# Ternary weights made during the convolution, and VectorE's centred input formed in the middle of the feed-forward body

## The diff under test

Three things are changed.

1. The stages `w1` and `w2` are gone. In `ssm`, SP and ScalarE are written out head by head instead of looping. Behind the windows of heads 0 to 11 ScalarE sums the magnitudes of one of twelve 1 MB weight chunks. SP sends the sums through memory so that each partition gets all of them, and VectorE forms both means after head 13 (`scale`), between two loops. Behind the windows of heads 14 to 25 ScalarE makes one ternary chunk in two passes (Identity with scale and large bias, then Sign), and SP stores it to memory as bf16. Several buffers of `tin` and `ssm` move into one region `arena`, which later holds the transposed weights.
2. `tout` now turns `qT` without ScalarE's copy, has four buffers for x in place of two, loads and transposes one ternary chunk behind each of the batches 2 to 13, copies it out on ScalarE alone, and takes the layer norm's moments of batch n-1 behind the additions of batch n. `finish_vector` follows.
3. In `ffn`, u of tile n+2 is formed after product 2 of tile n, its largest magnitude after product 3, and the rest of `front` (one one-column instruction fewer) stays behind `scales`. The last of these, `kappa`, takes two SBUF operands as before.

```diff
 def ssm_attention(...):                                  # SP
+            def weight_in(c, used, value):
+                if value > 0:
+                    sp.wait_ge(used, value)
...
+                sp.dma_start(wf[:, c % 2, :, :], src).then_inc(w_loaded[c % 2], 16)
+            for h in range(H0):
+                strip_in(h)
+                if h < WC:
+                    weight_in(h, sum_done, h - 1)
+                if h == WC:
+                    sp.wait_ge(sum_done, WC)
...
+                if h == WC + 1:
+                    sp.wait_ge(sum_out, 32)
...
+                if TERN_H - 2 <= h < TERN_H - 2 + WC:
+                    c = h - TERN_H + 2
+                    weight_in(c, tern_done, c - 1)
+                if TERN_H < h <= TERN_H + WC:
+                    c = h - TERN_H - 1
+                    sp.wait_ge(tern_done, c + 1)
+                    sp.dma_start(tern[c], wq[:, c % 2, :, :].rearrange("p i d -> p (i d)")).then_inc(tern_out[c % 2], 16)
         @block.scalar
+            def magnitudes(c):
+                act.wait_ge(w_loaded[c % 2], 16 * (c // 2 + 1))
+                nc.scalar.activation(wq[:, c % 2, :, :], wf[:, c % 2, :, :], ACT.Abs, accum_out=sums[:, c:c + 1]).then_inc(sum_done, 1)
+            def ternary(c):
+                act.wait_ge(w_loaded[c % 2], 16 * (WC // 2 + c // 2 + 1))
+                if c == 0:
+                    act.wait_ge(rs_done, 1)
...
+                nc.scalar.activation(w, w, ACT.Identity, scale=rs[:, k:k + 1], bias=up[:, 0:1]).then_inc(rounded, 1)
+                act.wait_ge(rounded, c + 1)
+                nc.scalar.activation(wq[:, c % 2, :, :], w, ACT.Sign, bias=down[:, 0:1]).then_inc(tern_done, 1)
+            for h in range(H0):
+                windows(h)
+                if h < WC:
+                    magnitudes(h)
+                if TERN_H <= h < TERN_H + WC:
+                    ternary(h - TERN_H)
         @block.vector
+            def scale():
+                dve.wait_ge(wide_in, 16)
+                nc.vector.tensor_reduce(tot[:, 0:1], wide[:, 0:W1C * P], AX.X, ALU.add)
+                ch.step(nc.vector.tensor_reduce(tot[:, 1:2], wide[:, W1C * P:WC * P], AX.X, ALU.add))
...
 def transpose_out(...):
+            for n in range(B):                            # SP
+                x_in(n)
+                if n < 2:
+                    w_in(n)
+                if 0 <= n - FIRST - 1 and n - FIRST + 1 < WC:
+                    w_in(n - FIRST + 1)
+            for n in range(B):                            # TensorE
+                batch(n)
+                if 0 <= n - FIRST < WC:
+                    weight(n - FIRST)
+            for n in range(B + 1):                        # VectorE
+                if n < B:
+                    dve.wait_ge(xl[n % XS], 16 * (n // XS + 1))
                     for t in range(CT):
                         dve.wait_ge(t_done, CT * n + t + 1)
+                        nc.vector.tensor_tensor(at(X, CT * n + t), pt[CT * (n % 2) + t][:, :], xin[:, n % XS, t, :], ALU.add).then_inc(x_done, 1)
+                if n > 0:
+                    dve.wait_ge(x_done, CT * n)
+                    norm.tile_stats(dve, CT * (n - 1), n - 1, group=CT)
+            norm.finish_vector(dve)
 def bit_ffn(...):                                         # VectorE
             def body(n, s):
...
                 product(n, s, 2)
+                if ahead:
+                    centred(n + 2, s)
                 gate(n, s, 3)
                 maximum(n, s, 2)
                 product(n, s, 3)
+                if ahead:
+                    largest(n + 2, s)
                 maximum(n, s, 3)
                 scales(n, s)
+                if ahead:
                     front(n + 2, s)
-def ternary_weight(...)
-def layer0_ffn(...)
```

More of the change, by code:

```diff
@@ L29 @@
 ROUND = 1.5 * 2.0 ** 23
+F1, F2 = 2 * 4 * L, 4 * L
+QB = 127.0
 class Chain:
@@ L274, in _, with strip_in @@
         def _(sp):
[L276 to L281, removed]
+            def strip_in(h):
+                sp.wait_ge(strip_free, h + 1)
+                src = kpad[h:h + 1, 1:1 + L]
+                src = bass.AP(tensor=src.tensor, offset=src.offset, ap=[[1, P], [1, L]])
+                sp.dma_start(strip[:, h % 2, :], src).then_inc(sl[h % 2], 16)
@@ L283, in _, with windows @@
+            for slot in range(2):
+                sp.wait_ge(tern_out[slot], 16 * WC // 2)
         @block.scalar
         def _(act):
[L285 to L291, removed]
+            def windows(h):
+                for src, dst, free, done in ((cT, kw, kw_free, kw_done), (qT, qw, qw_free, qw_done)):
+                    act.wait_ge(free, h + 1)
+                    nc.scalar.copy(dst[:, h % 2, :, 0:HD0], head(src, h)).then_inc(done, 1)
+                    nc.scalar.copy(dst[:, h % 2, :, HD0:WRAP], head(src, h)[:, :, 0:WRAP - HD0]).then_inc(done, 1)
@@ L432, in _, with x_in @@
         def _(sp):
[L433 to L437, removed]
+            def x_in(n):
+                if n >= XS:
+                    sp.wait_ge(x_done, CT * (n - XS + 1))
+                sp.dma_start(xin[:, n % XS, :, :], x[n].rearrange("(t p) l -> p t l", p=P)).then_inc(xl[n % XS], 16)
@@ L439, in _ @@
         @block.scalar
         def _(act):
[L441 to L461, removed]
+            for c in range(WC):
+                for half in range(2):
+                    act.wait_ge(w_done, 2 * c + half + 1)
+                    for j in range(2):
+                        i = 2 * half + j
+                        if c < W1C:
+                            o = w1T[:, :, (4 * c + i) * P:(4 * c + i + 1) * P]
+                        else:
+                            o = w2T[:, 4 * i:4 * i + 4, (c - W1C) * P:(c - W1C + 1) * P]
+                        ins = nc.scalar.copy(o, pw[2 * (c % 2) + half][:, j, :, :])
+                    ins.then_inc(w_out, 1)
@@ L743, in body @@
             def body(n, s):
+                ahead = type(n) is not int or n < NT - 2
                 gate(n, s, 0)
@@ L764, in _ @@
             dve.wait_ge(S["g_loaded"], 16)
-            front(0, 0)
-            front(1, 1)
+            for n in range(2):
+                centred(n, n)
+                largest(n, n)
+                front(n, n)
             loop(dve, body)
@@ L1840, in program @@
     kpad = nc.dram_tensor("kpad", [H0, P + L], F32, kind="Internal").ap()
+    tern = nc.dram_tensor("ternary", [WC, P, 4 * L], BF16, kind="Internal").ap()
+    sums = nc.dram_tensor("w_sums", [1, WC * P], F32, kind="Internal").ap()
     with ExitStack() as ctx:
```

247 lines of the change are left out of this document (113 added, 134 removed).

## The program it belongs to

```python
def _weight_quant(w):
    s = jnp.clip(jnp.mean(jnp.abs(w)), 1e-05)
    q = jnp.clip(jnp.round(w / s), -1.0, 1.0) * s
def _act_quant(a):
    scale = QB / jnp.clip(jnp.max(jnp.abs(a), axis=-1, keepdims=True), 1e-05)
    q = jnp.clip(jnp.round(a * scale), -QB, QB) / scale
# feed-forward: h = rmsnorm(layernorm(x)) * g; gv = bitlinear(h, w_gv); value, gate = split(gv)
# x + bitlinear(value * silu(gate), w_out);   w_gv is (4096, 512), w_out is (512, 2048)
```

## Baseline

| | us |
|---|---|
| median of three runs | 3094.76 |
| the profiled execution | 3088.55 |
| its span, first to last instruction | 3086.9 |
| PE, DVE, ACT, POOL busy | 2405.8, 1921.4, 1158.5, 1241.1 |
| mean granted TensorE clock | 0.911 of full |

### Profiler output for the unedited kernel

How to read it: one execution, slowest core, us unless ns; L and a number is a source line. 1 busy time by engine, 2 the same in 40 slices (tenths; PEclk the granted TensorE clock), 3 DMA queues, 4 the chain that set the end, 5 groups by cost and what they waited for, 6 DMA issues and landing times. The chain is left out here.

```text
span 3086.9 us, 39445 instructions
## 1 busy us (share of the span) xinstructions
PE 2405.8 (78%) x10762; PEld 1137.9 (37%) x10796; DVE 1921.4 (62%) x3784; ACT 1158.5 (38%) x1598; POOL 1241.1 (40%) x1609
## 2 busy tenths in 40 slices
PE   5999983378788846998999999998985667289982
PEld 4666652233333321222222222222221445155551
DVE  7888886578888865666666666666661344144441
ACT  5111113533333311555555555555554211023320
POOL 3667650034433313233333333333312567555552
PEclk8999995599999967999999999999997777699996
DMA  6000006298000005455555555655521453399997
GB/s 227 21 23 21 24 27 204 101 302 255 0 0 0 0 21 104 85 103 106 109 114 100 101 110 106 108 108 98 97 54 58 178 228 117 107 269 284 279 262 156
DMA packets 247181, 359.83 MB, mean 117 GB/s; under 512 B 35828, under 2 KB 143860, under 8 KB 245536
## 3 DMA queue, kind: packets, MB, share of 16 engines
q1 hardware_dynamic: 196832, 250.82, 33.4%
q0 software_dynamic: 50240, 107.80, 14.0%
HBM read 195.83 MB, written 195.81 MB: 127 GB/s over the span
## 5 line engine op out<-in xcount | busy, mean ns | idle before, releaser
L1205 DVE TENSOR_REDUCE att_mx<-att_pm 128x1 f32<-128x512 f32 x1024 | 641.3, 685 | 405.1 <-PE att_pm L1401 400.3
L1320 ACT ACTIVATE att_pT<-att_pex 128x1024 f32<-128x1024 f32 x512 | 525.3, 1029 | 461.2 <-PE att_pex L1435 461.1
L1401 PE MATMUL att_pm<-att_ks,att_qs 96*128 96x512 bf16 x1024 | 403.1, 395 | 77.7 <-DVE att_mx L1205 39.6
L1435 PE MATMUL att_pex<-att_qs,att_ks 99*128 99x512 bf16 x1024 | 384.7, 383 | 5.7 <-DMA att_qs<-att_mrow 4.0
L363 PE MATMUL ssm_y<-ssm_kv,ssm_strip 128*128 128x320 f32 x1280 | 354.2, 436 | 30.2 <-POOL ssm_kv L306 29.7
L363 PEld LDWEIGHTS ssm_y<-ssm_kv,ssm_strip 128*128 128x128 f32 x1280 | 241.8, 191 | 142.4 <-POOL ssm_kv L306 45.3
L1234 POOL TENSOR_TENSOR att_pad<-att_zero 128x1 f32<-128x1 f32 x112 | 21.4, 191 | 670.8 <-ACT att_on L1293 552.5
L1418 PE MATMUL att_pav<-att_pT,att_va 128*32 128x512 f32 x2048 | 270.3, 605 | 15.6 <-ACT att_on L1293 13.8
L1401 PEld LDWEIGHTS att_pm<-att_ks,att_qs 96*128 96x128 bf16 x1024 | 99.4, 97 | 487.9 <-DVE att_mx L1205 414.9
L1531 POOL DMA_INDIRECT slot_rows<-route_xr,route_target x192 | 186.6, 972 | 95.3 <-issue 57.1
L822 ACT ACTIVATE ffn_th<-ffn_pg,ffn_chalf 128x512 f32<-128x512 f32 x128 | 88.0, 688 | 283.1 <-PE ffn_pv L874 215.8
(11 more groups left out here) (255 smaller groups left out, 4035.7 us busy)
## 6 DMA issues: line engine op xcount, KB each, us to landing
slot_rows<-ffn_blank SPq DMA_DIRECT2D x8, 4616.0 KB, 45.2
moe_xg<-slot_rows SPq DMA_DIRECT2D x64, 577.0 KB, 11.4
qk_parts<-att_prt SPq DMA_DIRECT2D x64, 384.0 KB, 2.5
att_qs<-qk_parts SPq DMA_DIRECT2D x192, 128.0 KB, 4.4
att_ks<-qk_parts SPq DMA_DIRECT2D x192, 128.0 KB, 7.7
weighted<-att_on POOLq DMA_DIRECT2D x64, 256.0 KB, 4.7
moe_wu<-in_L_ffn_w_up SPq DMA_DIRECT2D x64, 256.0 KB, 8.9
tin_xin<-in_x SPq DMA_DIRECT2D x16, 512.0 KB, 5.6
```

The costliest lines, as they stand in the source:

```text
L1205: nc.vector.tensor_reduce(mx[:, c:c + 1], pm[c % 2][:, :], AX.X, ALU.max).then_inc(S["mx_out"], 1)
L1320: nc.scalar.activation(pT[:, u % 2, h, :, :], pex[h % 2][:, :, :], ACT.Exp, scale=SCALE).then_inc(S["ex_out"], 1)
L1401: nc.tensor.matmul(pm[c % 2][:, :], qs[0:KS, s, j, q * P:(q + 1) * P], ks[0:KS, s, j, :], start=True, stop=True).then_inc(S["mx_mm"], 1)
L1435: mm = nc.tensor.matmul(pex[h % 2][:, k, :], ks[0:KS + PARTS, s, GH * (u // 2) + h, key * P:(key + 1) * P], qs[0:KS + PARTS, s, GH * (u // ...
```

## Expected

Bounds differed by stage: TensorE in the convolution, hardly overlapping pieces in `tout`, `w1`, `w2`, a ring of engines in `ffn`. Terms -76.8 + 1 - 8 = -84 gave 3004.6 profiled, 3011 us as median; range 2978 to 3040.

## Measured

Faster: a run takes 3.0% less time than it did.

The kernel after takes 2999.8 us (median of four runs, 2995.6 to 3008.68) against 3095.05 (four runs too); the ratio is 0.9697, with a 95% interval of 0.9672 to 0.9722. The forecast was 3011 us, with 2978 to 3040 as its range. The profiled execution took 2996.76 us with a span of 2994.8, so 92.1 us of span are gone.

| stage | before, us | after, us | difference |
|---|---|---|---|
| up to the convolution's first strip | 70.77 | 68.48 | -2.3 |
| convolution (`ssm`) | 387.62 | 388.39 | +0.8 |
| `tout`, `w1`, `w2` (after: `tout` alone) | 146.70 | 59.45 | -87.3 |
| feed-forward (`ffn`) | 508.24 | 504.72 | -3.5 |
| layer 1 | 1973.57 | 1973.76 | +0.2 |

The account below looks back on a forecast made before the run.

Parts of the forecast that it names:

- The stages that go: `tout`, `w1`, `w2`: one VectorE-set stage of about 70 us replaces 146.7, -76.8 us (bounds -80 and -68).
- The convolution: `ssm`: ScalarE's added weight passes are hidden; only the first ternary chunk's wait for `scale` costs, +1 us (0 to 8).
- The rival that ScalarE's queue becomes the bound: `ssm`: chunk landing plus passes exceed the 11 us in hand, 24 heads pay; +120 us at 5 us excess, 3131; 4%.
- The feed-forward: `ffn`: moving u and its maximum shortens each tile from 15.23 to 15.0 us, 0.25 x 31 tiles, -8 us.
- the ring: `ffn` tile: sc2, GpSimd's hq, TensorE's turn and third `up`, ScalarE's tanh, VectorE's gates and maxima to next sc2; 15.0 us.
- The rival that VectorE was the whole bound: `ffn`: VectorE's work sets the tile, which falls until TensorE stops it at 13.5 us; -54 us, 2965; 10%.
- u still held in the middle: `ffn`: GpSimd's pass over the earlier u still holds u, 16.6 us a tile, +51 us, 3062; 4%.
- TensorE at 1.2 GHz through `tout`: `tout`: TensorE's clock stays low, +8 us, 3019, inside the forecast's range; no separate chance.
- The convolution pays in part: `ssm`: each of 24 heads loses about 1.5 us from GpSimd's and VectorE's small margins, +36 us, 3047; 11%.

Follow-up runs that it names:

- keeping TensorE at work: Kernel after plus unused transposes of a constant on TensorE, 160 at the end of `tout` and 90 at the start of `ffn`: 2994.45 us, ratio 0.9678.
- u in the idle time: Kernel after with the centred input and its maximum moved right behind product 1, ahead of gate 2: 2971.65 us, ratio 0.9598.
- without a loop: Kernel after with early u, one-array kappa, reordered `tout` loads, extra transposes at both `ffn` ends, and all 32 tiles written out: 2963.62 us, ratio 0.9578.

## Looking back

### Why the prediction came out as it did

*The stages that go: -76.8 forecast, -87.3 measured.* The structure held: one stage, set by VectorE. Three terms were mis-sized. A batch takes 3.02 us and not 3.4, as I took the small instructions of a group of four tiles, 0.74, whole for a group of two; measured are 0.48, from 484.11 to 484.59, and additions and statistics overlap by a little. Over sixteen batches, 48.04 us from 460.71 to 508.75, that is -6.4. TensorE was given 3 us and cost none: of the two rows that I hesitated between, the clock of `tin` (0.94) was the nearer one, as 0.86 was granted here. The last moments and the finish came to 1.81 and 5.76 against 2.1 and 6.6. The sum is -10.5 us: 70 forecast, 59.45 measured.

*The convolution: +1 forecast, +0.8 measured, for a reason that doesn't exist.* I let the first ternary chunk stand behind head 14 and wait for the scales. In the code the chunks are made behind heads 16 to 27 and not, as the description of the change has it, 14 to 25; the scales are formed after head 13. In the trace they are ready at 244.4 us and the first ternary pass begins at 255.2; no head there is longer than its neighbours, and that wait never occurs. This step failed, and its price should have been nothing. The 0.8 us lie at the start, which the prediction left out: TensorE's first multiplication comes 5.16 us after the load of the first strip was issued instead of 3.57 (4.28 to 5.64 in the other kernels with this code), and the first head and the end give 0.85 of these 1.6 back. From 66 to 80 us the strips land 6.2 us after their issue where it was 3.4, and two weight chunks of 1 MB are loaded beside them; that the chunks slow the strips is likely, but no run leaves them out there. That ScalarE's passes are hidden was right: heads stay at 11.8 us throughout, and two extra passes behind ten of the magnitude heads change nothing.

*The rival that ScalarE's queue becomes the bound* had the place right and the price too high. Landing and passes don't add up head after head: with five extra passes the landing is hidden, and what counts is ScalarE's own work beyond a head's 11.78 us.

*The feed-forward: -8 forecast, -3.5 measured.* The legs of the ring came out as summed. In the tile shown, from the end of sc2 at 812.99 to the third `up` are 5.85 us (forecast 5.79), to gate 2 are 2.71 (2.71), to the end of the next sc2 are 6.40 (5.28 + 1.2). The 29 gaps between sc2 that follow the third tile's add up to 8.45 us less than before. The step that failed is the count: "0.25 x 31 tiles" leaves out the ends. The first sc2 came 1.15 us later, the second and third gaps grew by 1.49 and 0.67, and the last sc2 to the next stage's load grew by 1.62 (the last `down` took 6.55 us against 4.95, over a clock that rose late; with the same feed-forward it took 4.92 in the kernel with two extra passes and 6.34 and 6.36 in two others, so this part may not be the change's). Of the start's 3.3 us some 1.9 are u and its maximum ahead of sc2 (0.5, 0.7 and 0.7 in tiles 0 to 2), where nothing had held u before, and about 1.4 go with the clock: three groups of multiplications at the half level (1.89, 1.91, 1.90 us) where before had two and a third of 1.09, and the turn of tile 0's `hq` in 1.89 instead of 1.07; keeping TensorE at work took 2.1 us off the first sc2, more than the kernel after had lost there. That TensorE stood idle 22.47 us ahead of the stage instead of 9.81 may be why, but isn't shown: with the feed-forward part alone, behind the stages of before, the third group took 1.44 and the turn 1.89 too. That u is short in its place and kappa is held without effect was right.

*The rival that VectorE was the whole bound* (2965) was wrong on the mechanism. Its size could nearly be had, with u in the idle time (2971.65), as the ring then shrinks to little more than TensorE's own time. I had set that at 13.5 us a tile; measured are 13.76 to 13.83 where no loop turns, and without a loop TensorE still waits 0.33 us of that for `hq`.

*u still held in the middle, and TensorE at 1.2 GHz through `tout`*: neither occurred; u is 0.75 and the transposes take 1.04 and 1.07.

*The convolution pays in part*: it didn't, as the heads behind the first stay at 11.8 us.

That the sum came within the range is partly luck. The stages gave 10.5 us more than forecast, the feed-forward 4.5 less, and the 2.3 us ahead of the convolution are no effect of the change that can be named; together the profiled execution lies 8 us under the 3004.6 forecast for it.

### What to carry to other kernels

Where engines pass a tile around in a ring, look for the idle time of the engine whose work is moved, and put the work into it: the same two instructions were worth 4.2 us with u ahead of gate 3 and 33.6 ahead of gate 2 (508.90 to 475.32), though u became short in both places. Work for an engine that is off the path was free here until its own sum exceeded the period, and then cost just the excess. A gain per tile isn't multiplied by all tiles until the first ones and the last are looked at, where other waits and the clock decide.

### What the runs showed of the hardware that was not expected

- After the wait of TensorE for tile 0's `hq`, 4.0 to 4.5 us, the granted clock had fallen in nearly all kernels (sixteen transposes in 1.89 us). Only before, behind 4.10 us, they took 1.07, and there it fell just behind them: the next two groups of multiplications took 1.86 and 1.83. With extra transposes in the wait it stayed up in both places tried.
- The turn of TensorE's loop is a gap of 0.76 or 1.05 us where the other tile has 0.40. In the kernel after the 0.76 is there too (ahead of the multiplication at 827.91) and costs nothing, as sc2 come 14.97 apart in both tiles; with u in the idle time it is seen in every second tile.
- Two small columns read by one VectorE instruction cost 0.86 us more than one column read twice, the second time as the scalar, while GpSimd runs a pass.
